# An extra dense product ahead of each group of scores, and a kept input added behind the last tiles

**Profiler page.** How to read it: one execution, slowest core, us unless ns; L and a number is a source line. 1 busy time by engine, 2 the same in 40 slices (tenths; PEclk the granted TensorE clock), 3 DMA queues, 4 the chain that set the end, 5 groups by cost and what they waited for, 6 DMA issues and landing times. The chain is left out here.

```text
span 4086.8 us, 87779 instructions
## 1 busy us (share of the span) xinstructions
PE 3833.4 (94%) x34540; PEld 3141.2 (77%) x34540; DVE 2589.3 (63%) x4911; ACT 2064.5 (51%) x3809; POOL 1882.5 (46%) x1668
## 2 busy tenths in 40 slices
PE   8886998989985999999999999999999999999996
PEld 4564554889864888888888888888888888888885
DVE  3456553754445766776677766776667766776663
ACT  2332554322234655665556555665556555655552
POOL 0011222000016765666566666666566656665651
PEclk9987787999957999999999999999999999999998
DMA  2000000100002100210011100220012100210101
GB/s 91 1 1 13 1 1 1 53 32 11 1 17 64 46 24 20 61 53 24 20 37 53 45 23 21 58 56 24 20 32 59 44 20 24 59 55 20 25 21 54
DMA packets 102007, 131.47 MB, mean 32 GB/s; under 512 B 27839, under 2 KB 73186, under 8 KB 101602
## 3 DMA queue, kind: packets, MB, share of 16 engines
q1 hardware_dynamic: 101602, 125.86, 11.1%
HBM read 63.62 MB, written 4.19 MB: 17 GB/s over the span
## 5 line engine op out<-in xcount | busy, mean ns | idle before, releaser
L2010 POOL TENSOR_TENSOR l_rot<-l_raw,l_turn 128x256 f32<-128x256 f32 x384 | 310.2, 808 | 590.5 <-ACT l_raw L1941 570.1
L2019 POOL TENSOR_TENSOR l_norm<-l_norm,l_minus_half 128x16 f32<-128x16 f32 x192 | 567.5, 2956 | 10.2
L1800 PE MATMUL psum<-l_wq_hi,l_xT_hi 128*128 128x512 f32 x1152 | 504.5, 438 | 26.2 <-DVE l_xT_lo L2050 12.0
L2016 POOL TENSOR_TENSOR l_qr<-l_qr,l_rot 128x512 f32<-128x512 f32 x384 | 493.9, 1296 | 35.0 <-DVE l_qr L2059 7.2
L1802 PE MATMUL psum<-l_wq_hi,l_xT_lo 128*128 128x512 f32 x1152 | 457.5, 397 | 0.0
L1801 PE MATMUL psum<-l_wq_lo,l_xT_hi 128*128 128x512 f32 x1152 | 456.0, 396 | 0.0
L2079 DVE TENSOR_REDUCE l_smax<-psum 128x4 f32<-128x512 f32 x384 | 247.3, 685 | 237.8 <-PE psum L1835 237.8
L1964 ACT COPY l_probT<-psum 128x512 f32<-128x512 f32 x384 | 215.9, 591 | 279.1 <-PE psum L1843 279.1
L1873 PE MATMUL psum<-l_wo,l_oT 128*128 128x256 f32 x1536 | 347.2, 379 | 1.5 <-ACT l_oT L1969 1.5
L2059 DVE TENSOR_TENSOR l_qr<-psum,l_turn 128x512 f32<-128x512 f32 x384 | 262.4, 684 | 124.3 <-ACT l_raw L1941 124.2
L1873 PEld LDWEIGHTS psum<-l_wo,l_oT 128*128 128x128 f32 x1536 | 291.2, 190 | 45.0 <-ACT l_oT L1969 1.9
(11 more groups left out here) (297 smaller groups left out, 9118.9 us busy)
## 6 DMA issues: line engine op xcount, KB each, us to landing
l_v_even<-l_v_odd SPq DMA_DIRECT2D x168, 264.0 KB, 3.8
l_stage<-L_ffn_Wqkv SPq DMA_DIRECT2D x72, 256.0 KB, 3.0
ex_w<-L_ffn_w SPq DMA_DIRECT2D x16, 512.0 KB, 4.6
l_wo<-L_ffn_Wo SPq DMA_DIRECT2D x6, 1024.0 KB, 5.6
l_xs<-x_all SPq DMA_DIRECT2D x96, 64.0 KB
l_xs<-x_all SPq DMA_DIRECT2D x96, 63.5 KB
xa_wkv<-L_xattn_Wkv SPq DMA_DIRECT2D x2, 2048.0 KB, 14.7
l_stage<-L_ffn_W SPq DMA_DIRECT2D x12, 341.0 KB, 4.4
```

Of the source, the lines that this page charges most:

```text
L1800: nc.tensor.matmul(dst, xT_tile(xT_hi, d, t), wq_hi[:, d, cut], start=(d == 0), stop=False)
L2010: nc.gpsimd.tensor_tensor(r3[:, :, 0:HALF], q3[:, :, HALF:DH], sn[:, :, 0:HALF].to_broadcast([P, 8, HALF]), ALU.mult)
L2016: nc.gpsimd.tensor_tensor(qr[:, n % 4], qr[:, n % 4], rot[:, n % 2], ALU.add).then_inc(add_done, 1)
L2019: nc.gpsimd.tensor_tensor(norm[:, n % 4], norm[:, n % 4], minus_half[:], ALU.pow).then_inc(pow_done, 1)
```

**Timings so far.**

- median of 3 runs: 4090.24 us (4088.31 to 4092.77)
- the profiled execution's own time: 4088.54 us
- its span: 4086.8 us
- busy, whole span: PE, DVE, ACT, POOL: 94%, 63%, 51%, 46%
- granted TensorE clock, mean of the span: 0.942
- causal attention: about 350 to 710 us
- closing stage: about 4062 to 4086.8 us

**Computes.**

```python
def _mha(x, w_qkv, w_o):          # 16 heads of 16, s = 512, causal
    q, k, v = (to_heads(q), to_heads(k), to_heads(v))
    q = _rope(q, cos, sin)
    k = _rope(k, cos, sin)
    scores = jnp.einsum('bhqd,bhkd->bhqk', q, k) / jnp.sqrt(jnp.float32(HD))
    scores = jnp.where(causal, scores, -jnp.inf)
    attn = jax.nn.softmax(scores, axis=-1)
    y = jnp.einsum('bhqk,bhkd->bhqd', attn, v)
...
x = x + _L0_xattn_ref(_layernorm(x, axis=-1), ctx_2048, ...)
x = x + _L0_ffn_ref(_layernorm(x, axis=-1), ...)              # _mha, then experts
x = x + _L1_xattn_ref(ctx_2048, _layernorm(x, axis=-1), ...)
x = x + _L1_ffn_ref(_layernorm(x, axis=-1), ...)              # six local layers
return x
```

**Patch.** In causal attention, each group of scores (`first` and `second`) is preceded by one product of the 128x128 identity in bf16 with four copies of itself, 512 columns, written to the first bank of the pair. The first product of the group starts a new sum there and overwrites it.

In the local layers, x_kept is loaded whole by one DMA behind the last `v_mix`, into the space of the weights `wq_hi`. VectorE adds it to tiles 0 to 13 right behind the `ffn` addition of the last layer's tile 13, and to tiles 14 and 15 behind theirs. SyncE stores the output in six pieces of 4, 4, 4, 2, 1 and 1 tiles. The closing stage is removed.

```diff
@@ -590,6 +590,8 @@
                     at = pair_turn[kind, n]
                     if at >= PAIRS:
                         pe.wait_ge(*pair_free[at - PAIRS])
+                    nc.tensor.matmul(bank[2 * (at % PAIRS)].rearrange("p (j q) -> p j q", q=P), ident_bf[:], ident_bf[:, None, :].to_broadcast([P, 4, P]),
+                                     start=True, stop=True, skip_group_check=True)
                     return bank[2 * (at % PAIRS)], bank[2 * (at % PAIRS) + 1]
 
                 def one_to(kind, n):
@@ -1542,7 +1544,7 @@
 }
 
 
-def local_layers(nc, mem, w):
+def local_layers(nc, mem, w, out):
 
     with ExitStack() as ctx:
         def sb(name, shape, dt=F32):
@@ -1593,13 +1595,14 @@
                           "setup table xt_full xhi_done xlo_done chunk_full sq_done raw_done cos_done ss_max ss_done rot_done add_done pow_done qn_done "
                           "v_done v_mixed qk_full qk_read s_full s_max s_read exp_done pt_full pt_read o_full o_recip o_read ot_full ot_read "
                           "p_full xa_done xs_even xs_odd bn_done mv_done rstd_done xn_done xnt_full y_done yhi_done ylo_done ga_full gelu_done h_done "
-                          "f_full xf_done st_0 st_1 st_2 whi_done w_done wo_in w2_in cols_even cols_odd scale_in")
+                          "f_full xf_done st_0 st_1 st_2 whi_done w_done wo_in w2_in cols_even cols_odd scale_in kept_in kept_added stored")
         (setup, table, xt_full, xhi_done, xlo_done, chunk_full, sq_done, raw_done, cos_done, ss_max, ss_done, rot_done, add_done, pow_done, qn_done,
          v_done, v_mixed, qk_full, qk_read, s_full, s_max, s_read, exp_done, pt_full, pt_read, o_full, o_recip, o_read, ot_full, ot_read,
          p_full, xa_done, xs_even, xs_odd, bn_done, mv_done, rstd_done, xn_done, xnt_full, y_done, yhi_done, ylo_done, ga_full, gelu_done, h_done,
-         f_full, xf_done, st_0, st_1, st_2, whi_done, w_done, wo_in, w2_in, cols_even, cols_odd, scale_in) = sems.all
+         f_full, xf_done, st_0, st_1, st_2, whi_done, w_done, wo_in, w2_in, cols_even, cols_odd, scale_in, kept_in, kept_added, stored) = sems.all
         stage_in, xs_in, cols_in = (st_0, st_1, st_2), (xs_even, xs_odd), (cols_even, cols_odd)
 
+        kept = wq_hi[:].bitcast(F32).rearrange("p c n -> p (c n)")[:, 0:NT * D]
         mask = stage[:, 0, 0:3 * P].rearrange("p (k q) -> p k q", k=3)
         with nc.Block() as block:
             @block.sync
@@ -1758,6 +1761,14 @@
                         sp.dma_start(xs[1:P, n % 2, P:D], x[0:P - 1, i, P:D]).then_inc(arrived, 16)
                         before = x[P - 1:P, i - 1, P:D] if i % T > 0 else zero[:]
                         sp.dma_start(xs[0:1, n % 2, P:D], before).then_inc(arrived, 16)
+                    if (kind, n) == ("v_mix", TILES - 1):
+                        sp.wait_ge(chunk_full, 6 * TILES)
+                        sp.dma_start(kept, w["x_kept"]).then_inc(kept_in, 16)
+                for group in (range(0, 4), range(4, 8), range(8, 12), range(12, 14), range(14, 15), range(15, 16)):
+                    b, t = group[0] // T, group[0] % T
+                    sp.wait_ge(kept_added, group[-1] + 1)
+                    sp.dma_start(out[b, t * P:(t + len(group)) * P].rearrange("(t p) d -> p t d", p=P), x[:, group[0]:group[-1] + 1]).then_inc(stored, 16)
+                sp.wait_ge(stored, 16 * 6)
 
             @block.tensor
             def _(pe):
@@ -2101,6 +2112,11 @@
                         full, done = (p_full, xa_done) if kind == "project" else (f_full, xf_done)
                         dve.wait_ge(full, n + 1)
                         nc.vector.tensor_tensor(x[:, n % NT], x[:, n % NT], out_bank(kind, n)[:, 0:D], ALU.add).then_inc(done, 1)
+                        if kind == "ffn" and n >= TILES - 3:
+                            dve.wait_ge(kept_in, 16)
+                            for i in range(NT - 2) if n == TILES - 3 else range(n % NT, n % NT + 1):
+                                dve.wait_ge(xf_done, TILES - NT + i + 1)
+                                nc.vector.tensor_tensor(x[:, i], x[:, i], kept[:, i * D:(i + 1) * D], ALU.add).then_inc(kept_added, 1)
                     elif kind == "stats":
                         dve.wait_ge(xs_in[n % 2], 48 * (n // 2 + 1))
                         if n >= 2:
@@ -2126,32 +2142,6 @@
                         nc.vector.scalar_tensor_tensor(h[part, i], big_bank(kind, n)[part, 0:PAIR], cols[part, layer % 2, i:i + 1], gate[part, n % 2],
                                                        ALU.add, ALU.mult).then_inc(h_done, 1)
                 dve.wait_ge(xf_done, TILES)
-        clear(nc, sems.all)
-
-
-def finish(nc, mem, w, out):
-
-    x_all = mem["x_all"]
-    with ExitStack() as ctx:
-        kept = ctx.enter_context(nc.sbuf_tensor("kept_x", [P, B, T * D], F32))
-        sems = Semaphores(nc, ctx, "fin", "loaded added stored")
-        loaded, added, stored = sems.all
-        with nc.Block() as block:
-            @block.sync
-            def _(sp):
-                for b in range(B):
-                    sp.dma_start(kept[:, b], w["x_kept"][:, b * T * D:(b + 1) * T * D]).then_inc(loaded, 16)
-                    sp.wait_ge(loaded, 16 * (b + 1))
-                for b in range(B):
-                    sp.wait_ge(added, b + 1)
-                    sp.dma_start(out[b].rearrange("(t p) d -> p t d", p=P), x_all[:, b].rearrange("p (t d) -> p t d", t=T)).then_inc(stored, 16)
-                sp.wait_ge(stored, 16 * B)
-
-            @block.vector
-            def _(dve):
-                for b in range(B):
-                    dve.wait_ge(loaded, 16 * (b + 1))
-                    nc.vector.tensor_tensor(x_all[:, b], x_all[:, b], kept[:, b], ALU.add).then_inc(added, 1)
         clear(nc, sems.all)
 
 
@@ -2182,8 +2172,7 @@
                 causal_attention(nc, mem, w)
                 experts(nc, mem, w)
             memory_attention(nc, mem, w)
-        local_layers(nc, mem, w)
-        finish(nc, mem, w, out)
+        local_layers(nc, mem, w, out)
 
 
 def shape_constants():
```

**Forecast.** The prediction took TensorE to set the pace of causal attention, at a mean clock of 0.76. From 4090 us it took off 20 us there and 16 us at the end, giving 4054 us, range 4025 to 4088.

**After the run.** Run time stayed within half a per cent, down by 0.46%.

| | before | changed |
|---|---|---|
| median of 5 runs | 4088.31 us (4086.64 to 4092.77) | 4074.16 us (4065.80 to 4075.92) |
| ratio to before | | 0.9954, 95% interval 0.9943 to 0.9966 |
| the profiled execution's own time | 4088.54 us | 4065.96 us |
| its span | 4086.8 us | 4064.2 us |
| granted clock, mean of the span | 0.942 | 0.961 |

The kernel became faster by 14 us in the medians, by 0.34% to 0.57% in the interval. The changed kernel's five times lie in two heaps, 4066 us twice and 4074 to 4076 us three times; the trace is of the first heap, 8 us under the median. The ratio's middle, 0.9954, is 19 us; the 14 us of the medians are its lower edge.

The account below looks back on a forecast made before the run.

Parts of the forecast that it names:

- 20 us gained in causal attention by the added products: Causal attention: 60 us back from a faster TensorE clock, 40 us of added product time, so 20 us gained.
- 16 us at the end: End of the kernel: about 17 us go after the last layer's addition, 1 us is given back for early adds.
- The step on the added products: Causal attention: dense products lift TensorE's clock from 0.76 to nearly 1.0 and gain 20 us net.
- the 7.1 us of storing and clearing stay: End of the kernel: the 7.1 us from the last kept addition to the end of the span remain.
- the fourteen early adds: Last layer, VectorE: fourteen adds of 0.42 us, 6 us, ahead of the last gates; slack leaves 1 us lost.
- The added work: Causal attention: 216 products at 0.23 us cost 50 us on TensorE; idle time absorbs some, 40 us are added.
- The clock's return: Causal attention: at nearly full clock 326 us of old TensorE work shrink towards 248, 78 less; 60 come back.
- The forecast's strongest way to a slower kernel: Causal attention: clock stays at 0.76, 216 products cost 65 us, about 50 outside idle time; the kernel takes 4124 us.

**Why the prediction was right in direction and wrong in its parts.**

The forecast was 4054 us, 36 us less than before: 20 us gained in causal attention by the added products and 16 us at the end. Measured were 4074.16 us against 4088.31 us. The direction came out right by the end of the kernel alone. The step on the added products had the wrong sign, and the wide range, 4025 to 4088 us, covered that: in this part it is luck.

**The main cause of the gain is the end of the kernel.** With the end changed and no dense products the kernel took 4063.88 us against 4086.09 us, 22 us less. In the traces, the time from the last layer's addition to the end of the span fell from 24.9 to 3.4 us. Two parts make up these 21.5 us. Before, 17.8 us passed from that addition to the last addition of the kept input (4061.93 to 4079.73): 1.2 us to the first load, then four loads of 512 KB, one after another, with their adds. Now one load of 2 MB, which lands in 9.8 us, is issued 58 us before the end, and one add of one tile remains, done 0.5 us behind the layer's addition. And the time from the last addition of the kept input to the end fell from 7.1 to 2.9 us.

**The end was put too low, at 16 us.** The step that failed is that "the 7.1 us of storing and clearing stay". They were mostly 2 MB that left in one burst, because the store of the first batch stood in the queue behind the load of the last. With the new end but all stores held back until the last addition, the 2.9 us rose to 8.8 us. The forecast also gave back 1 us for the fourteen early adds. They took 4.78 us on VectorE, less than the 6 us reckoned from single ones, and VectorE had caught up four gates later. From the layer's third-last addition to its last the traces show 14.51 us where it was 14.29, so 0.2 us were lost.

**The step on the added products missed in sign.** The forecast multiplied TensorE's 326 us of busy time with the mean clock of 0.76, took the 78 us between them as what a full clock could save, counted 60 of them as coming back, and set 40 us of added work against them. That the clock rises was right: 0.75 to 0.93 over the stage. But the dense products alone made the kernel 10.6 us slower, 4096.71 against 4086.09 us (ratio 1.0017 to 1.0035). With the new end in both kernels the medians say the same, 4074.16 against 4063.88 us, but there the intervals of the ratios overlap.

- The added work: 0.23 us for each product was right. In the traces TensorE's idle time in the stage fell by 10.4 us, from 43.9 to 33.5, so 10 of the 50 us were absorbed, as forecast. With the products on 48 rows, which take as long at the same clock and lift it hardly at all (0.80), the kernel took 39 us more than without any. That this equals the forecast's 40 us is partly luck: the 40 us were meant for full clock, where a second set of the same products cost only 27 to 31 us, and for a clock that stays low the forecast had 50.
- The clock's return is the term that was mis-sized: the same products on 128 rows were 29 us better than on 48 (34 by the ratios), not 60. The traces give the same size as an estimate: TensorE's busy time grew by 14.9 us where 50 were added, so the old work gave back about 35, beside the forecast's 78 before waits.
- Two things made it small. The clock rose to 0.93 and not to nearly 1.0; scaled as the forecast did, that is 64 us and not 83 (331 us of busy time, from 0.75). And the score products don't scale with the clock: two mask products with two score products took 1.05 us from start to start at a clock of 0.50 and 0.64 us at 1.00, four copies 0.55 and 0.39 us, where half was assumed. How the shortfall divides between the two was not measured, nor why these pieces gain less than half.
- What TensorE saves also isn't all time saved. The added product stands between the freeing of a pair of banks and the scores, so each reader waits behind it too. What that is worth was not measured by itself.

**The forecast's strongest way to a slower kernel** was that the clock stays at 0.76, with 4124 us. That did not happen, but the products on 48 rows show what it is worth: 4103 us, at a clock of 0.80.

The parts don't add up exactly. The end alone (22 us less) and the products alone (10.6 us more) sum to 11.6 us less; the medians show 14 us less, the ratio 14 to 23 us less. The intervals overlap. Why the changed kernel's times fall in two heaps 8 us apart was not settled: only one of the faster heap has a trace. Its clock over the whole span is 0.961 in that heap and 0.958 to 0.959 in the other.

**What to carry to other kernels.**

Before products are added only to keep TensorE's clock up, find a piece of the work that runs at both levels of the clock and read from its starts how much shorter it gets; scaling all busy time with the mean clock promised 60 us here. In this kernel 216 products of 512 columns cost 39 us in the form on 48 rows, which hardly lifts the clock, and the lift by the form on 128 rows brought back 29. Measure such a change without what it is bundled with: here the new end alone did no worse than the whole change (4063.88 against 4074.16 us), and the products alone were a loss. At the end of a kernel, look at the order of the DMA queue: loads that depend on nothing late can go in tens of us early, and the last store should hold only the last tile.

**What the runs showed of the hardware.**

- **The same busy time, two clocks.** From 440 to 480 us TensorE was busy for 36.8 us with either form of the added product, and the clock was 0.62 with 48 rows and 0.92 with 128. In the runs of the 48-row kernel the span's clock (0.944 to 0.947) was that of the new end with no added products at all.
- **Shorter products on all 128 rows did not lift it so far either.** With 216 products of 128 columns the stage stayed at 0.80 and the kernel's span at 0.945 to 0.948; with 512 columns it was 0.93 and 0.958 to 0.961. From 440 to 480 us TensorE was busy for 37.2 us with the short ones, at a clock of 0.63.
- **Twice the clock did not halve the time of these pieces.** Two mask products with two score products on 48 rows took 1.05 us at the lower level and 0.64 us at the higher, four copies of 128 columns 0.55 and 0.39 us.
- **A last store of 128 KB landed in 1.7 us**, where four of 512 KB in a row took 4.6 us each (median). The Trainium skill (DMA: Bandwidth & Descriptors, "Anatomy of one DMA — SWDGE (gpsimd) path") gives some 2.0 us of fixed cost for a DMA issued from GpSimd. This store went out by SyncE's queue and took less in all; no DMA of this kind from GpSimd was measured here.
- **The same instructions took 372.8 to 379.8 us** for causal attention in three executions, so a change of under 7 us in this stage can't be read from one trace.
